# A state with one image on each half of the partitions, turned 128 columns at a time

**Profile.** One profiled execution on the slowest core, in us unless ns is written; L12 is line 12 of the kernel. 1 busy time (PEld: TensorE's weight loads), 2 busy tenths in 40 slices (PEclk: granted clock), 3 DMA queues, 4 the chain that ended last, 5 costly groups with the idle time before them and its releaser, 6 DMA issues. The chain is left out here.

```text
span 1337.7 us, 13505 instructions; the slowest of 8 cores (1306.6 to 1337.7 us)
## 1 busy us (share of the span) xinstructions
PE 1114.9 (83%) x4758; PEld 709.6 (53%) x4758; DVE 1007.2 (75%) x1458; ACT 818.5 (61%) x943; POOL 422.2 (32%) x355
## 2 busy tenths in 40 slices
PE   3864159999999999999999999834789789989997
PEld 3853146556565655556565655412343334449986
DVE  1789949999999999999999999914456544753333
ACT  0767645667666766666666666611466547678775
POOL 0256632221212122121212222101333324428554
PEclk9876579999999999999999999966889989999999
DMA  5778780232252132420424204029999996837678
GB/s 168 242 262 287 294 263 16 87 111 89 87 169 87 66 118 103 152 103 32 153 103 151 90 31 137 32 81 223 258 221 234 229 220 178 204 86 257 214 230 280
DMA packets 122097, 212.35 MB, mean 159 GB/s; under 512 B 3844, under 2 KB 97182, under 8 KB 113054
## 3 DMA queue, kind: packets, MB, share of 16 engines
q1 hardware_dynamic: 122030, 211.50, 53.0%
HBM read 139.39 MB, written 72.09 MB: 158 GB/s over the span
## 5 line engine op out<-in xcount | busy, mean ns | idle before, releaser
L1044 PE MATMUL pC<-xn,tp 112*128 112x512 f32 x512 | 239.2, 627 | 28.0 <-DMA tp<-in_taps 28.0
L858 POOL TENSOR_TENSOR tmp<-fi 128x512 f32<-128x512 f32 x32 | 40.8, 1274 | 525.0 <-DVE n L836 493.4
L1044 PEld LDWEIGHTS pC<-xn,tp 112*128 112x128 f32 x512 | 100.6, 200 | 155.3 <-issue 115.9
L1229 POOL TENSOR_SCALAR xn<-xg,rstd_x,nmr_x 112x1024 f32<-112x1024 f32 (+1 forms) x128 | 106.4, 850 | 220.7 <-PE pC L1044 106.1
L1088 ACT ACTIVATE zt<-pC 64x512 f32<-64x512 f32 x128 | 75.7, 591 | 105.7 <-PE pC L1044 97.9
L735 ACT ACTIVATE tmp<-tmp 128x512 f32<-128x512 f32 x128 | 80.5, 630 | 90.1 <-POOL tmp L861 76.4
L619 PE MATMUL pZ<-first,xnT 128*128 128x256 f32 x512 | 133.1, 383 | 0.0
L645 PE MATMUL pZ<-n,nident 128*128 128x512 f32 x192 | 97.3, 616 | 36.7 <-DVE n L835 36.7
L1198 DVE TENSOR_TENSOR hs<-zt,pC 64x512 f32<-64x512 f32 x128 | 87.7, 685 | 48.6 <-ACT zt L1088 44.5
L1329 ACT ACTIVATE hT<-dT,bias_o,scale_o 64x512 f32<-64x512 f32 x128 | 100.1, 782 | 30.4 <-PE dT L1302 28.6
L714 ACT ACTIVATE fi<-pZ 128x1024 f32<-128x1024 f32 x64 | 65.6, 1024 | 71.9 <-PE pZ L619 71.5
(11 more groups left out here) (157 smaller groups left out, 2445.4 us busy)
## 6 DMA issues: line engine op xcount, KB each, us to landing
xg<-x SPq DMA_DIRECT2D x32, 896.0 KB, 11.0
tabs<-tabs SPq DMA_DIRECT2D x8, 2560.0 KB, 16.4
stage<-tabs SPq DMA_DIRECT2D x16, 1280.0 KB, 8.1
stage<-in_x SPq DMA_DIRECT2D x8, 2048.0 KB, 11.1
stage<-in_x SPq DMA_DIRECT2D x16, 1024.0 KB, 10.4
x<-ot SPq DMA_DIRECT2D x8, 2048.0 KB
xs<-x SPq DMA_DIRECT2D x32, 512.0 KB, 9.3
x1t<-x1n SPq DMA_DIRECT2D x16, 1024.0 KB, 6.6
```

The source lines that it names most:

```text
L1044: last = pe.matmul(pC[c % NPS][:, :], tp[g % NTP][:, cc, dist, :], xn[g % 2][:, cc, :, :, dist:dist + K], start=dist == 0, stop=dist == 1)
L1229: p.tensor_scalar(view(dst[:, 0, 0, b, to:to + 1], [B * (K + 1), BLK], [BLK * B * (K + 1), CG], [1, k1 - k0]), src[:, :, b, :, k0:k1], rst ...
```

**Starting point.**

- time, median of 3 runs: 1341.13 us (1338.23 to 1348.3)
- profiled execution, time: 1339.6 us
- its span, slowest core (core 5): 1337.7 us
- spans of the 8 cores: 1306.6 to 1337.7 us
- mean granted TensorE clock: 0.928 (core 5) to 0.935
- TensorE matmul, busy share of the span: 83%
- VectorE / ScalarE / GpSimd: 75% / 61% / 32%
- first and last start of the convolution's matmuls: 923.8 and 1194.7 us
- first start of the turning transposes: 1199.9 us

**Computes.**

```python
gate_A = sigmoid(conv(gA, x)); gate_B = sigmoid(conv(gB, x))
a_t = conv(A, ones) * gate_A                 # zero but near the corner of the image
b_t = conv(B, x) * gate_B
gate_seq, h_tilde_seq = [a_t] * 8, [b_t] * 8
log_z = -softplus(-gate_seq); log_coeffs = -softplus(gate_seq)
log_values = log_z + log(softplus(h_tilde_seq) + 1e-6)
log_h = heinsen_scan_log(log_coeffs, log_values)
return exp(log_h[-1]) @ W_out + b_out
# the caller: x = x + layer1(_gn(x), ...)
```

**Change tried.**

`hs` has a slot for each channel (128 slots of 256 columns), and each image has one half of the partitions. The columns of `xn` are ordered by image first. PSUM in `layer1` is a ring of three pairs of banks; a pair of channels is convolved into one, and ScalarE and VectorE then work by image, on both channels of the pair at once, so that each operation still has 64 partitions x 512. In `output` a tile holds the same block of rows of both images; a step turns four blocks of 128 x 128 rather than eight of 128 x 64, ScalarE moves them in one operation of 128 x 512, and each tile's load and each tile's store are two transfers, one for each image. The copy that sorted the corner's channels is dropped, and the channels' order on the host is the natural one. The lengths of the waits in `coefficients` and `corner_tap` follow.

```diff
-        xn = [sb(f"xn{i}", [KIN, CG, BLK, B, K + 1]) for i in range(2)]
+        xn = [sb(f"xn{i}", [KIN, CG, B, BLK, K + 1]) for i in range(2)]
         tp = [sb(f"tp{i}", [KIN, CG, 2, 2 * HR]) for i in range(NTP)]
-        zt = [sb(f"zt{i}", [P, PIX]) for i in range(2)]
+        zt = [sb(f"zt{i}", [P, 2, HPIX]) for i in range(2)]
...
-        NPS = 6
-        pC = [ctx.enter_context(nc.psum_tensor(f"pC{i}", [P, 512], F32)) for i in range(NPS)]
+        NPS = 3
+        pC = [ctx.enter_context(nc.psum_tensor(f"pC{i}", [P, 2, B, HPIX], F32)) for i in range(NPS)]
...
-                pe.wait_ge(a_c, 1)
+                pe.wait_ge(xc_in, 16 * B * 4)
                 for b in range(B):
                     for w in range(CORNER):
                         i = (b * CORNER + w) * CORNER
-                        last = pe.transpose(pX[:, i:i + CORNER], xq[:, b, w, :], s["ident"][0:CORNER, 0:CORNER])
+                        last = pe.transpose(pX[:, i:i + CORNER], xc[:, b, w, :], s["ident"][0:CORNER, 0:CORNER])
...
-                if c >= NPS:
-                    pe.wait_ge(bt_done, c - NPS + 1)
+                if c % 2 == 0 and c // 2 >= NPS:
+                    pe.wait_ge(bt_done, B * (c // 2 - NPS + 1))
                 for dist in range(2):
-                    last = pe.matmul(pC[c % NPS][:, :], tp[g % NTP][:, cc, dist, :], xn[g % 2][:, cc, :, :, dist:dist + K],
+                    last = pe.matmul(pC[c // 2 % NPS][:, c % 2, :, :], tp[g % NTP][:, cc, dist, :], xn[g % 2][:, cc, :, :, dist:dist + K],
...
-                act.wait_ge(bt_done, 2 * (pairs[-1] + 1))
-                z = flat(hs[:, pairs[0]:pairs[-1] + 1, :])
+                act.wait_ge(bt_done, B * (pairs[-1] + 1))
+                z = flat(hs[:, 2 * pairs[0]:2 * pairs[-1] + 2, :])
...
-                    act.wait_ge(bt_done, 2 * (q - 1))
-                for i in range(2):
-
-                    lo = i * HR
-                    act.wait_ge(conv_done, 2 * q + i + 1)
-                    act.activation(zt[q % 2][lo:lo + HR, :], pC[(2 * q + i) % NPS][HR - lo:2 * HR - lo, :], ACT.Sigmoid).then_inc(z_done, 1)
+                    act.wait_ge(bt_done, B * (q - 1))
+                act.wait_ge(conv_done, 2 * q + 2)
+                for b in range(B):
+                    act.activation(zt[q % 2][b * HR:(b + 1) * HR, :, :], pC[q % NPS][HR:2 * HR, :, b, :], ACT.Sigmoid).then_inc(z_done, 1)
...
-                if q == CORNER_IN - 6:
-                    act.wait_ge(xc_in, 16 * B * 4)
-                    act.activation(view(xq[:, 0, 0, 0:1], [C, B * CORNER], [CH, 2], [1, CH]), view(xc[:, 0, 0, 0:1], [C, B * CORNER], [1, 2], [2, CH]),
-                                   ACT.Copy).then_inc(a_c, 1)
...
-                    v.wait_ge(z_done, 2 * q + i + 1)
-                    tts(hs[lo:lo + HR, q, :], zt[q % 2][lo:lo + HR, :], pC[(2 * q + i) % NPS][lo:lo + HR, :], ALU.mult).then_inc(bt_done, 1)
+                for b in range(B):
+                    v.wait_ge(z_done, B * q + b + 1)
+                    tts(hs[b * HR:(b + 1) * HR, 2 * q:2 * q + 2, :], zt[q % 2][b * HR:(b + 1) * HR, :, :], pC[q % NPS][0:HR, :, b, :], ALU.mult).then_inc(bt_done, 1)
...
-                        p.tensor_scalar(view(dst[:, 0, 0, b, to:to + 1], [B * (K + 1), BLK], [BLK * B * (K + 1), CG], [1, k1 - k0]),
+                        p.tensor_scalar(view(dst[:, 0, b, 0, to:to + 1], [K + 1, BLK], [BLK * B * (K + 1), CG], [1, k1 - k0]),
...
-    RB = P // HR
-    TILES = BLK // RB * B
+    TILES = BLK
...
-        hT = [sb(f"hT{i}", [P, KQ, RB, HR]) for i in range(2)]
-        pT = [ctx.enter_context(nc.psum_tensor(f"dT{i}", [P, RB, KQ, P], F32)) for i in range(2)]
+        hT = [sb(f"hT{i}", [P, KQ, B, HR]) for i in range(2)]
+        pT = [ctx.enter_context(nc.psum_tensor(f"dT{i}", [P, KQ, P], F32)) for i in range(2)]
...
-                    sp.wait_ge(y_out[t % NX], 16 * (t // NX))
-                b, _, h = rows(t)
-                sp.dma_start(xt[t % NX][:, :, :], x1n[b, h].rearrange("h r k c -> (h r) k c")).then_inc(x_in[t % NX], 16)
+                    sp.wait_ge(y_out[t % NX], 16 * B * (t // NX))
+                for b in range(B):
+                    sp.dma_start(xt[t % NX][b * HR:(b + 1) * HR, :, :], x1n[b, t * OH:(t + 1) * OH].rearrange("h r k c -> (h r) k c")).then_inc(x_in[t % NX], 16)
...
-                sp.dma_start(y[b, h].rearrange("h r k c -> (h r) k c"), xt[t % NX][:, :, :]).then_inc(y_out[t % NX], 16)
+                for b in range(B):
+                    sp.dma_start(y[b, t * OH:(t + 1) * OH].rearrange("h r k c -> (h r) k c"), xt[t % NX][b * HR:(b + 1) * HR, :, :]).then_inc(y_out[t % NX], 16)
...
-                t, st = divmod(n, STEPS)
-                b, e, _ = rows(t)
                 if n >= 2:
-                    pe.wait_ge(a_done, 2 * (n - 1))
-                for blk in range(RB):
-                    for k in range(KQ):
-                        col = ((e * RB + blk) * B + b) * K + st * KQ + k
-                        last = pe.transpose(pT[n % 2][0:PAIRS, blk, k, :], hs[:, :, col], s["ident"][:, :])
+                    pe.wait_ge(a_done, n - 1)
+                for k in range(KQ):
+                    last = pe.transpose(pT[n % 2][:, k, :], hs[:, :, n * KQ + k], s["ident"][:, :])
                 last.then_inc(pe_T, 1)
 
             def product(n):
                 if n >= 2:
                     pe.wait_ge(v_done, n - 1)
-                pe.wait_ge(a_done, 2 * (n + 1))
+                pe.wait_ge(a_done, n + 1)
...
-                for par in range(2):
-
-                    act.activation(hT[n % 2][par * PAIRS:(par + 1) * PAIRS, :, :, :].rearrange("p k e m -> p e k m"),
-                                   pT[n % 2][0:PAIRS, :, :, par * HR:(par + 1) * HR], ACT.Identity,
-                                   bias=s["bias_o"][0:PAIRS, :], scale=s["scale_o"][0:PAIRS, :]).then_inc(a_done, 1)
+                act.activation(flat(hT[n % 2][:, :, :, :]), flat(pT[n % 2][:, :, :]), ACT.Identity,
+                               bias=s["bias_o"][:, :], scale=s["scale_o"][:, :]).then_inc(a_done, 1)
...
-        hs = sb("hs", [P, PAIRS, PIX])
+        hs = sb("hs", [P, C, HPIX])
...
-                        out[0::2, o + TAPS - 1 - a, r0, dist, half, o, r1] = (conv, gate)[half][0::2, a, b]
-                        out[1::2, o + TAPS - 1 - a, r0, dist, half, o, r1] = (gate, conv)[half][1::2, a, b]
+                        out[:, o + TAPS - 1 - a, r0, dist, half, o, r1] = (conv, gate)[half][:, a, b]
```

More of the change, by code:

```diff
@@ L52 @@
 PIX = BLK * B * K
+HPIX = BLK * K
 PAIRS = CH
@@ L902, in layer1 @@
         NC = CORNER * CORNER
-        xc, xq = (flat(hs[0:CORNER, PAIRS - i * 7:PAIRS - i * 7 + 7, :])[:, 0:B * CORNER * C].rearrange("p (b w c) -> p b w c", b=B, w=CORNER)
-                  for i in (1, 2))
+        xc = flat(hs[0:CORNER, C - 14:C, :])[:, 0:B * CORNER * C].rearrange("p (b w c) -> p b w c", b=B, w=CORNER)
         cn = sb("cn", [C, CORNER, CORNER, B])
         acc, c1, c2 = (sb(n, [C, TAPS, TAPS, B]) for n in ("acc", "c1", "c2"))
-        NPS = 6
-        pC = [ctx.enter_context(nc.psum_tensor(f"pC{i}", [P, 512], F32)) for i in range(NPS)]
+        NPS = 3
+        pC = [ctx.enter_context(nc.psum_tensor(f"pC{i}", [P, 2, B, HPIX], F32)) for i in range(NPS)]
         pX = ctx.enter_context(nc.psum_tensor("pX", [P, 512], F32))
@@ L1156, in corner_tap @@
                 if i == 0:
-                    v.wait_ge(a_c, 1 + B)
+                    v.wait_ge(a_c, B)
                 else:
@@ L1173, in coefficients @@
                 if i == 0:
-                    v.wait_ge(a_c, B + 2)
+                    v.wait_ge(a_c, B + 1)
                     tts(acc[:, :, :, :], acc[:, :, :, :], view(s["a_taps"][:, 0:1], [1, TAPS], [TAPS, TAPS], [0, B]), ALU.mult).then_inc(v_c, 1)
                 if i == 1:
-                    v.wait_ge(a_c, B + 4)
+                    v.wait_ge(a_c, B + 3)
                     for k, ins in enumerate((lambda: tts(k2, k1, k1, ALU.mult),
@@ L1253, in output @@
         block = ctx.enter_context(nc.Block())
-        def rows(t):
-            b, e = divmod(t, BLK // RB)
-            return b, e, slice(e * RB * OH, (e + 1) * RB * OH)
         corners = {}
         for t in range(TILES):
-            b, e, _ = rows(t)
             for st in range(STEPS):
@@ L1265, in output @@
                     for k, r0, nr, j0 in ((0, 0, EDGE + 1, EDGE), (K - 1, R - EDGE, EDGE, 0)):
-                        if blk // RB == e and k // KQ == st:
-                            found.append((blk % RB, o0, no, i0, k % KQ, r0, nr, j0, b))
+                        if blk == t and k // KQ == st:
+                            found += [(o0, no, i0, k % KQ, r0, nr, j0, b) for b in range(B)]
                 corners[t * STEPS + st] = found
@@ L1285, in _ @@
                     load(t + NX - 1)
-                b, _, h = rows(t)
                 sp.wait_ge(v_done, (t + 1) * STEPS)
```

(18 more changed lines are left out.)

**Forecast.** The prediction took SyncE's queue to bound the last stage and TensorE the convolution; -2 us in the first tiles and +0.6 us at the convolution's end gave about -1.5 us of 1341, so 1339 us, range 1325 to 1352.

**Outcome.** Run time went up by 1.4%.

The kernel after takes 1361.55 us (median), against 1342.02 us before beside it: a ratio of 1.0139, 95% interval 1.0096 to 1.0182. It is slower, by 19.5 us, and outside the range that was forecast. Here and in the experiments a time is the median of all runs of a kernel and a ratio compares the fast runs alone, since in some runs the cores of one die show a lower granted clock and take some per cent longer.

The account below looks back on a forecast made before the run.

Parts of the forecast that it names:

- TensorE's share of the last stage: Last stage: TensorE looks like the limit, but SyncE's queue, 98.4 us of waits for stores, sets the end; TensorE only waits longer.
- The 7.5 us that TensorE was said to need a tile: Last stage: TensorE needs roughly 7.5 us a tile, against a period of about 9.0 us in SyncE's queue.
- the transposes freed: Last stage: halving the transposes, 67.8 us of TensorE, frees about 34 us of its time.
- the convolution: Convolution: TensorE stays the limit, 239.2 us busy, stopping only for the taps, 28.0 us; same work per channel, no new stalls.
- The 0.6 us forecast for the end of the convolution: End of the convolution: both sigmoids wait for the last channel, one ScalarE and one VectorE operation more, about 0.6 us lost.
- the period stays near 9 us: Last stage: 1 MB in and 1 MB out a tile through the same in-order queue keep the period near 9 us.
- the first tiles: Last stage, first two tiles, before stores fill the queue: the faster TensorE helps, gaining about 2 us.
- The way to the other side: Last stage: halved transfers on 64 partitions and two more issues add 1.2 us a period, 1355 us; slower by over 1%: 0.15.

**Why the prediction was right and wrong.**

The main cause of the measured outcome is that each load and each store of the last stage became two transfers, each to or from one half of the partitions (0 to 63, or 64 to 127). Such loads, one after the other, moved 224 GB/s with the DMA engines busy all the time, where loads over all 128 partitions moved 372 GB/s. The last stage goes at the pace of SyncE's chain of store, load, store, so its period rose from 8.93 to 10.09 us a tile, and its first and last tiles took 6.1 us more. Put alone into the kernel before, the lower and upper halves gave 1361.44 us against 1339.68 us (ratio 1.0136, interval 1.0069 to 1.0203); taken alone out of the kernel after, they gave 1340.83 us (ratio 1.0000).

Point by point:

- **Right: TensorE's share of the last stage is worth nothing.** The forecast said that this stage is ruled by SyncE, whose loads wait twelve times for a store, so that fewer transposes and one ScalarE move in place of two only lengthen TensorE's wait. With the transfers of before and the rest of the change, the kernel took 1.0000 times the time of before (0.9962 to 1.0039). TensorE's idle time before its products rose to 23.0 us there, from 9.1 us. The 7.5 us that TensorE was said to need a tile does not follow from its terms, which give 6.6 us (71.1 and 33.9 us over 16 tiles); in that kernel it was busy 6.7 us a tile.
- **Off in size: the transposes freed.** The forecast gave 34 us of TensorE's busy time, half of 67.8 us. It was 15.9 us: a transpose with 128 stationary columns took 333 ns, not the 277 ns of one with 64. That miss cost nothing, since the path lay elsewhere.
- **Right: the convolution.** No new stalls were forecast for PSUM in pairs of banks and sigmoids by image. TensorE's busy time was 237.3 us (239.2 before), its waits 26.1 us, all for the taps (28.0 before), and the last stage began at 1186.4 us in the mean of the cores, against 1184.0 us. The 0.6 us forecast for the end of the convolution is too small to be told apart in that.
- **Wrong: "the period stays near 9 us", since a tile still moves 1 MB in and 1 MB out through the same in-order queue.** This is the step that failed. It took the number of bytes and the queue as all that sets a transfer's time, and put at nothing, in the sum, which partitions a transfer touches. The period was 10.09 us, 1.16 us more; over twelve tiles that is 13.9 us. No transfer to 64 partitions alone stood in the last stage before, so its rows had no price for one.
- **Wrong in sign: the first tiles.** A gain of about 2 us was forecast for them, as TensorE is quicker before the stores fill the queue. The first store came 15.4 us after the first load, against 12.5 us: those tiles wait for their loads, which went at 224 GB/s in place of 372. With the transfers of before and the rest of the change it came after 12.3 us, so even there the gain was some 0.2 us. The end, from the thirteenth store on, lost another 3.2 us. Neither loss was in the sum.
- **The way to the other side was the right one, at too low a price and chance, and with one cause too many.** It named the halved transfers on 64 partitions and the additional issues, 1.2 us a tile, and 1355 us. The period did rise by 1.16 us, but the 1.2 us came without a working, so that the two agree so closely is in part luck; what it lacked were the 6.1 us outside the twelve periods. Of its two causes the partitions are the one that costs: two transfers a tile over the even and the odd partitions, with SyncE just as busy (1.1 us for a load, 1.2 us for a store), took 1340.59 us, ratio 1.0005. There the twelve waits for a store fell from 91.6 to 77.0 us in the mean of the cores and made up for most of the longer issues; with lower and upper halves they stayed at 90.9 us. What the issues add where the transfers are slow was not separated.

The Trainium skill states this mechanism in "SBUF — State Buffer", section "Door 1: The DMA port swizzle (why `[64,N]` ≈ `[32,N]`)": a DMA's bandwidth depends on how many of 16 SBUF ports its partitions reach; 0 to 63 reach 8 of them, 64 to 127 the other 8, and all 128 reach all 16. The traces agree in effect: 224 GB/s for halves, 372 GB/s for the whole. Under the same title the Trainium skill says in the section "Can I just issue two DMAs to hit both halves?" that two transfers, one on each half, run hardly faster than one, and that the "only way to hit all 16 ports is one transfer spanning all 128 partitions". The first agrees with the halves here. The second does not hold to the letter: transfers of only 64 partitions, every second one, moved 391 and 380 GB/s, as the map of partitions to ports in the section on Door 1 would have it, and the measurement decides. The ports themselves are in no row of these traces; the runs show that the partitions decide, and the Trainium skill says why.

A rival was the piece of DRAM that a transfer reads, 512 KB in one piece for a half, every second 8 KB for every second partition. Other loads of the kernel before, of 512 KB in one piece to all 128 partitions, moved 355 GB/s, so a piece of that size does not make a load slow by itself; for stores no row shows it.

What sets the length of the period stays open. The rates of the first loads do not hold over the twelve tiles, where loads and stores are under way together. The view by window over ten tiles of the kernel before (core 5) and over eight of the kernel after (core 0), with the DMA share and GB/s at the end:

```profile
1228.20:1321.00 92.80, 86.03 (x724) 81.18 (x723) 32.13 (x49) 71.90 (x93) 49.99 (x40) 1.00 0.72 227
```

```profile
1248.00:1331.00 83.00, 60.13 (x385) 58.61 (x385) 21.85 (x32) 24.97 (x32) 39.58 (x32) 0.82 0.72 203
```

The DMA engines were busy 0.72 of the time in both, so while busy they moved about 315 and 282 GB/s (an estimate, 227 and 203 over 0.72). By that the halves cost a tenth of the rate there and not 40%, which is nearer to the 13% by which the period grew. Why a tile takes 8.93 us in the kernel before, and how the loss is shared between loads and stores, was not tried.

**What to carry to other kernels.**

When a layout puts one image on each half of the partitions, look at what it does to the transfers: a DMA that touches only partitions 0 to 63 or 64 to 127 moved at about 0.6 of the full rate here, even with the other half's transfer right behind it, while one over every second partition lost nothing. A stage whose queue lets each load go only after a store, in order, passes a slower transfer on to every tile, and gives nothing back for faster compute: price the transfers there before the engines. The even and odd partitions are no ready cure for a layout with one image on each half: in the runs here such a pair of transfers carried the rows of one image. The first loads of a stage, which run alone, show the rate of a transfer's shape with the least else mixed in.

**What the runs showed of the hardware that was not expected.**

- The busy share of the DMA engines does not show the loss: over the first loads it was 0.97 at 372 GB/s and 1.01 at 224 GB/s. Bytes a second, beside it, do.
- Two transfers of 512 KB in place of one of 1 MB, issued back to back, cost nothing that the times show (1.0005 and 1.0002), though SyncE spends 1.1 us rather than 0.32 us on a load; in one profiled execution each, the last stage was 1.4 and 2.7 us longer than with one transfer. That holds for transfers over every second partition.
- A transpose that turns 128 stationary columns takes 322 to 333 ns on TensorE in these kernels, one that turns 64 takes 277 ns, and its weight load 246 ns against 152 ns; the granted clock was lower in the kernels with 128, so the shape and the clock may both have a part in it; they were not separated.
- With TensorE waiting more in the last stage, its granted clock over most of the twelve tiles was 0.82 (kernel after) and 0.93 (one transfer a tile), against 1.00 before, mixtures of the 1.2 and the 2.4 GHz level. It cost no time that these runs can measure: the kernel at 0.93 took 1.0000 times the time of before, and the kernel before with lower and upper halves lost as much as the kernel after at a clock of 0.95.
